# Accumulating another column chunk of a graph convolution early, and reordering its last blocks

### What is the reference?

```python
m = x[src]                                   # L0: one of 8 weights for each edge, summed by destination
h = sum_t where(etype == t, m @ W_w[t], 0)
x = layernorm(x + elu(segment_sum(h, dst) + x @ W_res + b_res))

def conv(x, W, b):                           # L1: A + I with symmetric normalization
    return D^-1/2 (A + I) D^-1/2 (x @ W) + b
h = relu(batch_norm(conv(x, W1, b1)))
h = relu(batch_norm(conv(h, W2, b2)))
h = relu(conv(h, W3, b3))
out = layernorm(x + conv(h, W3, b3))
```

### What was edited?

Chunk 0 of the first convolution is accumulated from blocks 6 to 17 on, in bank 6, for sources 0 to 14: one source a block (two matmuls behind tile 12), in block 17 also sources 0 to 2. For it the self loops of the first four sources are added in block 5. At the end of block 17 ScalarE copies the sum to SBUF, into the space of `lo_col` and `key_col`; behind block 24 `take_partial` puts it back into PSUM with a multiplication by the identity. Chunks 1 to 5 now take the place of 0 to 4 in blocks 18 to 23. Block 23 adds two sources to them instead of three; source 21 is added in block 24, around the embedding of block 23, in the place of chunk 6, which goes behind block 24's last steps. Sources 22 and 23 of chunks 1 to 5 are added in the final `finish_chunk`. The steps of block 23 use bank 0 in the place of `pst` for its turn and product, and come ahead of and within the embedding of block 24. ScalarE's exp and root of block 23 move into block 24's round, and its exp of block 24 behind block 23's turn and product.

```diff
-EARLY = 5
-HELD = 18
+SPARE = 6
+SPARED = 15
...
+        gcol = sb("gcol", [P, 2 * NG], F16)
+        lo_col, key_col = gcol[:, 0:NG], gcol[:, NG:2 * NG]
+        partial = gcol[:, 0:2 * QC].bitcast(F32)
...
-            with rounds(A0 + 1, A1) as j:
+            with rounds(A0 + 1, SPARE - 1) as j:
+                body(j, AG)
+            body(SPARE - 1, AG)
+            with rounds(SPARE, A1) as j:
                 body(j, AG)
...
-        def turned(late):
+        def turned(m, late):
+            if is_at(m, NB - 2):
+                return acc[:, 0, 0:F]
             return pst[:, 2, :] if late else acc[:, 4, 0:F]
...
         def bank_of(c, q):
-            return (c + 2) % NCH if q == 0 else c
+            return (c + 1) % NCH if q == 0 else c
...
# ScalarE
                 evacuate(1)
+                if last:
+                    finish_exp(j - 1)
+                    finish_roots(j - 1)
+                    residual(j)
                 if older:
-                    if last:
-                        residual(j)
                     finish_y(j - 2, late)
                 evacuate(2)
-                if not first:
+                if not first and not last:
                     finish_exp(j - 1)
...
+                if is_at(j, A1):
+                    act.wait_ge(k_pa, NG + AHS + 1)
+                    nc.scalar.copy(partial, acc[:, 6, 0:QC]).then_inc(k_av, 1)
             over_rounds(act, work, act.Fori)
             first_half(NB - 1)
-            finish_roots(NB - 2)
-            finish_exp(NB - 1)
             finish_turn(NB - 2, True)
             finish_y(NB - 2, True)
+            finish_exp(NB - 1)
             finish_roots(NB - 1)
...
# DVE
-                    for s in range(NB * q // 3, NB * (q + 1) // 3):
+                    for s in range(max(4, NB * q // 3), NB * (q + 1) // 3):
...
-                    if i == (LASTT - 1 if last else 13) and older:
+                    if i == 13 and older:
                         finish_low(j - 2, late)
+                    if i == 16 and is_at(j, SPARE - 1):
+                        dve.wait_ge(k_av, 2 + -(-QC // (GA * GW)))
+                        for s in range(4):
+                            v = add_loops(s)
+                        v.then_inc(k_id, 1)
                 if not first:
                     finish_stats(j - 1)
+                if last:
+                    finish_low(j - 2, True)
...
             dve.wait_ge(k_ob, NB - 1)
+            finish_low(NB - 2, True)
             finish_z(NB - 1)
             nc.vector.memset(S[:, DW:], 0.0)
             finish_stats(NB - 1)
-            finish_low(NB - 2, True)
             finish_x1(NB - 1)
...
# TensorE
                     nc.tensor.matmul(pst[:, 1, :], Zs[:, t, :], Ww[:, t, :], start=(t == 0), stop=False)
+                if is_at(m, NB - 1):
+                    finish_y(NB - 2, True)
                 nc.tensor.matmul(pst[:, 1, :], hbr, Wres[:], start=False, stop=False)
...
-            def early_chunks(s):
-
-                for half in range(2):
-                    for c in range(EARLY):
+            def early_chunks(s, halves=(0, 1), chunks=range(1, 6)):
+
+                for half in halves:
+                    for c in chunks:
...
+            def spare_source(s):
+                for half in range(2):
...
+                    nc.tensor.matmul(acc[:, 6, 0:QC], lhs, rhs, start=False, stop=False, skip_group_check=True)
+
...
+            def take_partial():
+                nc.tensor.matmul(acc[:, bank_of(0, 0), 0:QC], ident, partial, start=True, stop=False, skip_group_check=True)
...
                     else:
-                        s = DONE + min(q, 2)
-                        if q == 3:
-                            pe.wait_ge(k_yl, s + 2)
+                        s = DONE + q
...
+                    if i == B_ENDS and last:
+                        early_chunks(NB - 4, [0], range(1, 4))
                     if i == (B_ENDS if last else 4 if late else 6) and not first:
                         embed(j - 1, late)
                     if i == B_ENDS and last:
+                        early_chunks(NB - 4, [0], range(4, 6))
+                        early_chunks(NB - 4, [1])
                         residual_turn(j, True)
-                        late_chunk(NCH - 1, range(0, NB - 3))
                         finish_y(j - 2, late)
...
-                    if i == 16 and late:
+                    if i == 16 and late and not is_at(j, NB - 2) and not last:
                         source(3)
+                    if i == 12 and spare:
+                        spare_source(j - 3)
+                    if i in (4, 14, 15) and is_at(j, A1):
+                        spare_source((4, 14, 15).index(i))
...
             over_rounds(pe, work, pe.Fori)
-            pe.wait_ge(k_yl, NB - 1)
-            early_chunks(NB - 3)
+            take_partial()
+            finish_turn(NB - 2, True)
             embed(NB - 1, True)
-            late_chunk(NCH - 2, range(0, 5))
-            finish_turn(NB - 2, True)
-            late_chunk(NCH - 2, range(5, 8))
-            finish_y(NB - 2, True)
-            late_chunk(NCH - 2, range(8, 14))
+            late_chunk(0, range(SPARED, NB - 3))
+            pe.wait_ge(k_yl, NB)
             finish_turn(NB - 1, True)
-            late_chunk(NCH - 2, range(14, 17))
+            late_chunk(0, [NB - 3, NB - 2])
             finish_y(NB - 1, True)
-            late_chunk(NCH - 2, range(17, HELD))
-            early_chunks(NB - 2)
-            late_chunk(NCH - 1, [NB - 3, NB - 2])
+            late_chunk(NCH - 1, range(0, NB - 2))
             pe.wait_ge(k_yl, NB + 1)
...
-            for c in range(EARLY):
-                finish_chunk(c, [NB - 1], bank=bank_of(c, 0))
-            finish_chunk(NCH - 2, range(HELD, NB), bank=bank_of(NCH - 2, 0))
-            finish_chunk(NCH - 1, [NB - 1], bank=bank_of(NCH - 1, 0))
+            finish_chunk(0, [NB - 1], bank=bank_of(0, 0))
+            for c in range(1, 6):
+                finish_chunk(c, [NB - 3, NB - 2, NB - 1], bank=bank_of(c, 0))
+            finish_chunk(NCH - 1, [NB - 2, NB - 1], bank=bank_of(NCH - 1, 0))
```

More of the change, by code:

```diff
@@ L162, in build @@
         rel_col = sb("rel_col", [P, KT], F16)
-        lo_col = sb("lo_col", [P, NG], F16)
-        key_col = sb("key_col", [P, NG], F16)
+        gcol = sb("gcol", [P, 2 * NG], F16)
+        lo_col, key_col = gcol[:, 0:NG], gcol[:, NG:2 * NG]
+        partial = gcol[:, 0:2 * QC].bitcast(F32)
         head_col = sb("head_col", [P, TB], I32)
@@ L935, in over_rounds, with is_late, y_of @@
             body(NB - 1, 0)
+        def is_late(j, na):
+            return na == 0 and (not isinstance(j, int) or j > A1)
         def is_at(j, n):
             return isinstance(j, int) and j == n
-        def is_late(j, na):
-            return na == 0 and (not isinstance(j, int) or j > A1)
-        def turned(late):
+        def turned(m, late):
+            if is_at(m, NB - 2):
+                return acc[:, 0, 0:F]
             return pst[:, 2, :] if late else acc[:, 4, 0:F]
-        def y_of(late):
+        def y_of(m, late):
+            if is_at(m, NB - 2):
+                return acc[:, 0, F:2 * F]
             return pst[:, 3, :] if late else acc[:, 5, 0:F]
         def bank_of(c, q):
-            return (c + 2) % NCH if q == 0 else c
+            return (c + 1) % NCH if q == 0 else c
         def width(c):
@@ L1062, in finish_turn @@
                 act.wait_ge(k_tx, m + 1)
-                nc.scalar.copy(hb1, turned(late)).then_inc(k_hbx, 1)
+                nc.scalar.copy(hb1, turned(m, late)).then_inc(k_hbx, 1)
             def residual(m):
@@ L1071, in finish_y @@
                 act.sem_inc(s_pass, 1)
-                nc.scalar.activation(Yhl[:, bass.ds(m, 1), 0:F].rearrange("p a f -> p (a f)"), y_of(late), ACT.Copy,
+                nc.scalar.activation(Yhl[:, bass.ds(m, 1), 0:F].rearrange("p a f -> p (a f)"), y_of(m, late), ACT.Copy,
                                      scale=dcc[:, bass.ds(m, 1)]).then_inc(k_yh, 1)
@@ L1245, in finish_low @@
                 dve.wait_ge(k_yh, m + 1)
-                stt(Yhl[:, bass.ds(m, 1), F:2 * F].rearrange("p a f -> p (a f)"), y_of(late),
+                stt(Yhl[:, bass.ds(m, 1), F:2 * F].rearrange("p a f -> p (a f)"), y_of(m, late),
                     dcc[:, bass.ds(m, 1)], Yhl[:, bass.ds(m, 1), 0:F].rearrange("p a f -> p (a f)"), ALU.mult,
@@ L1533, in finish_turn @@
                 pe.wait_ge(k_ob, m + 1)
-                if late:
+                if is_at(m, NB - 2):
+                    pe.wait_ge(k_zs, 2 * NB - 1)
+                elif late:
                     pe.wait_ge(k_rh, m + (1 if is_at(m, NB - 1) else 2))
-                    if is_at(m, NB - 2):
+                    if is_at(m, NB - 1):
                         pe.wait_ge(k_z, NB)
                     pe.wait_ge(k_yl, m + 1)
-                nc.tensor.transpose(turned(late), ob1, ident).then_inc(k_tx, 1)
```

(40 more changed lines are left out.)

### Where does the old version spend its time?

The page is one execution under the profiler, slowest core; times in us unless marked ns, Lnnn a source line. Parts: engine busy times, 40 slices in busy tenths (PEclk is TensorE's granted clock), DMA queues, the critical chain, the costliest instruction groups (busy, mean ns, idle before and its releaser), DMA issues.

```text
span 816.2 us, 17588 instructions
## 1 busy us (share of the span) xinstructions
PE 667.2 (82%) x4404; PEld 408.1 (50%) x4404; DVE 481.3 (59%) x2220; ACT 282.5 (35%) x537; POOL 410.8 (50%) x428
## 2 busy tenths in 40 slices
PE   0287888888777677877678889879899999999994
PEld 0154555555555555555545555555455454554542
DVE  6856999999999988999743323334311631131145
ACT  3122555555554555454432212242211031120125
POOL 6777777777777777777777777740000000000000
PEclk9996988888888978787899999999999999999998
DMA  7422222222222222222222222212000000000032
GB/s 189 141 53 57 61 59 58 58 58 58 58 58 58 60 55 58 58 58 61 59 59 59 58 59 60 59 37 88 0 0 0 1 0 0 1 0 1 0 81 83
DMA packets 30678, 41.20 MB, mean 50 GB/s; under 512 B 9661, under 2 KB 21882, under 8 KB 30514
## 3 DMA queue, kind: packets, MB, share of 16 engines
q0 software_dynamic: 13712, 27.55, 12.9%
q1 hardware_dynamic: 15196, 11.09, 4.5%
q10 hardware_dynamic: 1734, 2.14, 1.0%
HBM read 35.68 MB, written 5.06 MB: 50 GB/s over the span
## 4 chain that ended last, share of the span: by engine, by line
PE 47%; POOL 23%; issue 11%; DVE 9%; DMA 5%; ACT 1%; DVEq 1%; SPq 0%; ACTq 0%; POOLq 0%
POOL R L971 22%; PE acc L1739 18%; PE acc L1636 8%; PE acc L1758 5%; DMA R<-scaled_rows,row_col 4%; PE pst L1528 3%; PE acc L1605 2%; DVE R L1316 2%; PE pst L1718 2%; PE acc L1578 2%; DVE R L1314 2%; DMA A<-in_x_dram 1%; POOL A L1902 1%; DVE R L1325 1%; PE acc L1585 1%
## 5 line engine op out<-in xcount | busy, mean ns | idle before, releaser
L971 POOL DMA_INDIRECT R<-scaled_rows,row_col x399 | 383.6, 961 | 121.6 <-issue 115.2
L1636 PE MATMUL acc<-R 128*128 128x384 f16 (+13 forms) x1402 | 218.8, 290 | 58.0 <-DMA R<-scaled_rows,row_col 54.6
L1316 DVE TENSOR_SCALAR R<-iota,key_col 128x125 f16<-128x125 f16 x625 | 174.0, 284 | 0.0
L1314 DVE TENSOR_SCALAR R<-iota,lo_col 128x128 f16<-128x128 f16 x625 | 164.2, 267 | 14.1 <-PE acc L1605 8.3
L1636 PEld LDWEIGHTS acc<-R 128*128 128x128 f16 x1402 | 113.6, 107 | 99.6 <-issue 32.1
L1325 DVE TENSOR_SCALAR R<-iota,rel_col 128x384 f16<-128x384 f16 x416 | 137.5, 341 | 37.2 <-PE acc L1636 34.9
L1739 PE MATMUL acc<-A,Yhl 128*128 x784 | 150.6, 353 | 0.0
L1105 ACT ACTIVATE A<-acc 128x500 f32 (+2 forms) x157 | 91.6, 584 | 156.0 <-PE acc L1605 154.5
L1605 PE MATMUL acc<-R 128*128 128x125 f16 x625 | 111.5, 249 | 25.8 <-DVE R L1316 19.3
L818 DVE SCALAR_TENSOR_TENSOR Yhl<-pst,dcc,Yhl 128x128 f32 (+1 forms) x82 | 23.9, 346 | 161.0 <-ACT Yhl L1158 135.5
L1739 PEld LDWEIGHTS acc<-A,Yhl 128*128 x784 | 69.9, 98 | 77.9
(11 more groups left out here) (194 smaller groups left out, 504.2 us busy)
## 6 DMA issues: line engine op xcount, KB each, us to landing
R<-scaled_rows,row_col POOLq DMA_INDIRECT x399
x_rows<-U SPq DMA_DIRECT2D x25, 64.0 KB
R<-degree_roots SPq DMA_DIRECT2D x1, 1600.0 KB, 6.3
U<-in_x_dram SPq DMA_DIRECT2D x24, 64.0 KB
out_dram<-A SPq DMA_DIRECT2D x6, 256.0 KB, 2.7
A<-in_x_dram ACTq DMA_DIRECT2D x2, 420.0 KB, 5.8
scaled_rows<-A SPq DMA_DIRECT2D x2, 420.0 KB
A<-in_x_dram ACTq DMA_DIRECT2D x2, 360.0 KB, 7.5
```

Of the source, the lines that this page charges most:

```text
L971: pool.indirect_dma_start(out=where[0:n, i, :], out_offset=None, in_=rows[:, :], in_offset=bass.IndirectOffsetOnAxis(ap=index[0:n], axis=0 ...
L1314: nc.vector.tensor_scalar(aoh[:, t % AHS, 0:P], iota16[:, 0:P], lo_col[:, bass.ds(c, 1)], None, ALU.is_equal)
L1316: nc.vector.tensor_scalar(aoh[:, t % AHS, P:P + KEYS], iota16[:, 0:KEYS], key_col[:, bass.ds(c, 1)], None, ALU.is_equal).then_inc(k_ao, 1)
L1636: v = nc.tensor.matmul(acc[:, h % 2, (c0 - HALF * h) * T:(c1 - HALF * h) * T], rows[:, i, part * F:(part + 1) * F], oh[:, i % OHS, (c0 - b ...
```

### How fast was the old version?

| | |
|---|---|
| time, median of 3 | 817.28 us (816.76 to 820.25) |
| profiled execution | 818.15 us, span 816.2 us |
| granted TensorE clock, mean | 0.91 |
| busy: PE, DVE, ACT, POOL | 667.2, 481.3, 282.5, 410.8 us |
| POOL gathers L971 | 399, 961 ns each |
| chain that ended last, by engine | PE 47%, POOL 23%, issue 11%, DVE 9%, DMA 5% |

### What was predicted before the run?

GpSimd's gathers were taken to set the pace until the last land, then the tail counts. Terms 1.9 + 3.5 - 0.8 + 1.2 = 5.8 us less gave 811.5 us, range 808.0 to 815.5.

### What happened to the run time?

The edit saved 0.59% of the run time.

The changed kernel takes 812.64 us (median of 5, 809.91 to 814.34) against 817.88 us (median of 5) for the kernel before on the same chip: a ratio of 0.9941, 95% interval 0.9924 to 0.9958. That is 5.2 us or 0.6% less. It is the slowest of the five executions, so the two traces show less of the gain than the medians do.

What follows compares the result with a forecast made beforehand.

Steps and rivals of the forecast that it cites:

- The move into the middle blocks is free: Blocks 6 to 17: chunk 0's 30 moved matmuls vanish in TensorE's 50.5 us of waits for rows, apart from occasional delays.
- The rival that priced the 30 at 10.5 us: Middle blocks tight on DVE and TensorE: 30 matmuls at 0.35 us lengthen rounds, 822 us; slower by over 0.5% given 0.08.
- The reordering as the source of the gain: Block 24's last steps: with block 23 served before, the root follows exp and its table load, 3.5 us less.
- 1.2 were forecast: Ahead of the final matmuls, behind block 24's embedding: less filler gives 1.2 us.
- The embedding of block 24 ends 1.9 us earlier: Tail: ten matmuls behind block 23's edges and the short chunk 6 leave; only some shows, 1.9 us.
- called small in the forecast: Moving chunk 0: the matmul bringing its partial sum back, like the copy and four DVE additions, is small; no size given.
- 3.9 us behind the embedding: Behind block 24's embedding: 3.5 for the root, minus 0.8 for waiting and a table load, plus 1.2 for less filler.

### Why the time came out near the forecast, and which steps missed

**The main cause.** The kernel became 5.2 us faster (817.88 to 812.64 us) because 30 matmuls of 512 columns, those of one chunk's first 15 sources, left TensorE's queue between the embedding of block 24 and the final chunks, where block 24's last steps stood among them, and went to blocks 6 to 17, where TensorE has slack. In the kernel before 46 matmuls of 512 columns stood in that place, 28 of them ahead of block 24's turn; in the changed kernel it is 18 and 14. With only these 30 put back (48 and 44) the kernel took 817.09 us, a ratio of 0.9993 (0.9982 to 1.0004) to the kernel before. There the 44 matmuls of chunk 0 took 9.60 us, 0.218 each, at a granted clock of 1.00, and the finished layernorm of block 24 waited for its turn from 555.10 to 561.04 us. The Trainium skill's page "TensorE: Matmul & The Clock Gate" (Wait — 56ns, not 53.3ns?) gives 215.7 ns from matmul to matmul of 512 columns at the full clock and 426.7 ns at the half; this case's traces agree, with 0.218 us here and 0.427 us in the changed kernel (three in 1.28 us) at a granted clock of 0.50.

**The move into the middle blocks is free: right.** The forecast put the 30 matmuls into TensorE's waits for gathered rows. With twice as many there the kernel took 813.42 us, and the last gather ended at 543.01 us against 543.32; with none there it ended at 542.52. GpSimd's gathers set the pace in all of them. The rival that priced the 30 at 10.5 us is refuted.

**The reordering as the source of the gain: wrong.** The forecast's largest term, 3.5 us, was that serving block 23 first lets block 24's root follow its statistics. The root did come sooner behind the embedding, 2.79 us in the place of 5.70. But with the old order put back, the 30 matmuls still in the middle, the kernel took 813.34 us: the order is worth some 0.7 us, not resolved by the intervals. In the kernel before the root was late because block 23's turn and product stood among chunk 5's matmuls; with fewer matmuls there, 1.3 of the 2.9 us come in either order (4.40 against 5.70). The other 1.6 us do come from the order, but in the old order the embedding ended 0.85 us sooner. The step that failed credited the whole wait to the order in which block 23 and block 24 are served. It did not ask how much of the wait is left once the matmuls that block 23's steps stood behind are gone, nor what the order costs ahead of the embedding.

The rest of the gain lies behind the root: from it to the first final matmul the kernel before took 5.31 us, the changed one 3.54, so 1.8 us less where 1.2 were forecast. The chain that ended last has these pieces in the kernel before, between the embedding and the final chunks (start, us, what; L1585 is chunk 5 and, in the last line, chunk 6, L1578 source 23, L1539 the turn of block 24 and ACT L1072 block 23's product leaving PSUM):

```profile
553.44 2.27 PE acc L1585 x10
...
555.82 1.29 PE acc L1585 x6
...
557.46 0.37 ACT Yhl L1072
...
560.07 0.33 PE pst L1539
560.39 1.29 PE acc L1585 x6
...
561.91 0.43 PE acc L1585 x2
562.34 2.16 PE acc L1578 x10
564.50 0.12 PE acc L1585 x4
```

And these in the changed kernel, behind block 24's turn:

```profile
558.07 0.86 PE acc L1618 x4
...
559.15 1.34 PE acc L1618 x46
```

Between block 24's turn and the final chunks stood 4.0 us of matmuls before (1.29 + 0.43 + 2.16 + 0.12); now it is 0.86 us, and 1.34 us of chunk 6 (46 matmuls of 64 columns), which came there from block 24's round. Not all that left went to the middle blocks: the 2.16 us are source 23 of five chunks, and sources 22 and 23 of five chunks are now added in the final chunks, 36 matmuls in the place of 26; there the chain that ended last runs through DVE's evacuations, from 561.04 us on. This part of the change was not undone by itself. With it in place but the 30 matmuls put back nothing was gained, so it is not enough alone; whether the gain needs it is open.

**The embedding of block 24 ends 1.9 us earlier: wrong.** It ended 10.68 us behind the last gather, against 10.55 before; in the changed kernel with the matmuls in the middle doubled it was 10.32. TensorE's first edges of block 24 started at 538.82 in the place of 540.05 us, but took 2.10 in the place of 1.17 us. These stretches bear on it (us, busy time of PE, PEld (TensorE's weight loads), DVE, ACT and POOL, granted clock of PE, DMA share, GB/s), first the kernel before, then the changed one, then the one with the 30 matmuls put back:

```profile
538.00:541.00 3.00, 3.00 (x21) 1.74 (x20) 0.41 (x2) 0.27 (x1) 2.20 (x3) 0.84 0.17 44
```

```profile
538.00:541.00 3.00, 2.18 (x14) 1.69 (x15) 0.64 (x2) 0.04 (x1) 2.27 (x3) 0.50 0.21 55
```

```profile
538.00:541.00 3.00, 2.73 (x24) 2.04 (x25) 0.69 (x2) 1.86 (x3) 2.39 (x3) 1.00 0.27 75
```

In the first two TensorE had waited 2.55 and 2.56 us for rows just before 535 us, and the granted clock fell to 0.50, the lower of its two levels (1.2 GHz). In the kernel before, ten matmuls followed and the clock was back at 1.00 when the edges came; in the changed kernel these were gone, TensorE waited another 1.48 us, and the edges ran at the half clock. In the three other kernels run with the 30 matmuls in the middle the same edges also took 2.10 us at 0.50. In the third above the wait before was only 0.72 us, the clock stayed at 1.00, the same edges took 1.18 us, and the embedding ended 8.92 us behind the last gather, 1.6 us sooner than before and near the forecast. But it had met the low clock one block earlier. There both kernels run the same code: behind waits for rows of 2.21 us (changed kernel) and 2.20 us (30 matmuls put back) the same ten matmuls took 2.32 and 3.64 us, with a granted clock of 1.00 and 0.64 from 521 to 525 us. The second came later to its next rows, and its next wait was short. What decides which block meets the low clock stays open, and putting the ten matmuls back alone was not tried, so the clock's share, up to the 1.8 us between 8.92 and 10.68, is read from these traces, not shown by an experiment.

The rest of the forecast's 1.9 us went to new work and to the new order. The two matmuls that bring the partial sum back, called small in the forecast, took 0.86 us on the path, and block 23's turn and product 0.30 and 0.22 us. ScalarE copies block 24's residual behind block 23's root, and TensorE waited 1.05 us for it. With the copy put first the kernel took 812.48 us and the embedding ended only 0.3 us sooner, since block 23's layernorm then came 0.7 us later; with all of the old order put back it ended 0.85 us sooner.

**The sum.** 5.8 us were forecast, 5.2 measured, and that it came so close is in part luck. In the two profiled executions 1.9 us for an earlier embedding were not there (it ended 0.1 us later behind the last gather), 3.9 us behind the embedding were 4.7, and the last gather and all that follows were 0.4 and 0.3 us later and longer: 3.8 us in all. The medians differ by 5.2 us, and where the faster executions of the changed kernel gain the rest is in no trace. The 4.7 us had another main source than the forecast said.

**What ends last now.** Behind the embedding it is block 24's own chain: TensorE is through with its 14 matmuls and then waits 0.64 us for the layernorm, which ends at 557.66 us. Behind the turn it is TensorE's matmuls again: the low half of block 24 is there at 560.03 us, and chunk 6 lasts to 560.49. The chain up to the turn holds a table load each for exp and root, 1.28 us apiece. The Trainium skill's page "ScalarE: Activation LUTs" (Table sets: the hidden batching unit) says that exp and sqrt lie in different sets, so a load goes with each change; the trace agrees on the loads. The same page of the Trainium skill (What ACT_TABLE_LOAD costs) makes its about 2.7 us for a change out of a load of about 1.28 us and a drain of about 1.38 us; the load agrees, but here the exp ends at 555.48 us, the load of the root begins at 555.50 and the root at 556.79, so a change took 1.3 us, and the measurement decides.

### What carries over to other kernels?

Work that fills an engine's queue while a chain of small steps runs is free only as long as it is shorter than the chain's gaps: here 14 matmuls (3.1 us) were, and 44 (9.6 us) were not. When an engine waits, ask what stands in the queue of the one it waits for before changing its own order. If the work needs only early data, do it in a stage that another engine paces, and keep the partial sum in SBUF. To find which part of a combined change earns the time, undo each part alone: here one took all of the gain back and another next to nothing, while a third, the sources deferred to the final chunks, was not undone.

### What did the runs show of the hardware?

Where TensorE's clock had fallen behind a wait for rows, the same work took up to nearly twice as long: the first twelve edge matmuls of the last block took 1.17 and 1.18 us at a granted clock of 1.00, and 2.10 us at 0.50. The length of the wait just before does not decide it alone: after waits of 2.21 and 2.20 us the same ten matmuls of another block took 2.32 us in one execution (granted clock 1.00 from 521 to 525 us) and 3.64 us in the other (0.64).
